# The bias of an expert layer as one more row of its second matrix, and the next norm's sums inside the layer's loop

## What was changed

The second bias `b2` of each expert is loaded as row 97 of the staging tile of the second matrix (into both of its chunks) and split with it; the hidden values get a 97th row that GpSimd fills once with the scale (high part) and zero (low part). The matmuls of the first chunk contract over 97 rows, those of the second over 96 as before. The load of `b2` to all partitions, its scaling and `add_b2` go. VectorE and TensorE no longer wait for the bias loads at the stage's start. After the first expert of an image, VectorE takes `bn_stats` of the image before it, and after the loop of the last one; `norm_statistics` is given these sums and skips its own pass. Arguments of `feed_forward` that only other stages had used are removed with their branches, which changes no instruction here.

```diff
-def split_weights(nc, tag, W1, W2, E, F, w1, w2, scale1):
+def split_weights(nc, tag, W1, W2, E, F, w1, w2, scale1, b2=None):
 ...
+    KB = HK if b2 is None else HK + 1
+    nload = 2 + HC if b2 is None else 2 + 2 * HC
 ...
-        s2 = sb(tag + "s2", [HK, 2, HC, C], F32)
+        s2 = sb(tag + "s2", [KB, 2, HC, C], F32)
 ...
-                    sp.dma_start(s2[:, e % 2, c, :], W2[e, HK * c:HK * c + HK, :]).then_inc(loaded[e % 2], 16)
+                    sp.dma_start(s2[0:HK, e % 2, c, :], W2[e, HK * c:HK * c + HK, :]).then_inc(loaded[e % 2], 16)
+                    if b2 is not None:
+                        sp.dma_start(s2[HK:KB, e % 2, c, :], b2[e:e + 1, :]).then_inc(loaded[e % 2], 16)
 ...
-def feed_forward(nc, S, tag, W1, b1, W2, b2, E, F, x_d=None, scale1=None, out=None, add_x=True):
+def feed_forward(nc, S, tag, W1, b1, W2, b2, E, F):
 ...
-    with nc.sbuf_tensor(tag + "w1", [CK, 2, 2, E, F], F16) as w1, nc.sbuf_tensor(tag + "w2", [HK, 2, E, HC, C], F16) as w2, ExitStack() as ctx:
-        split_weights(nc, tag, W1, W2, E, F, w1, w2, scale1)
+    with nc.sbuf_tensor(tag + "w1", [CK, 2, 2, E, F], F16) as w1, nc.sbuf_tensor(tag + "w2", [HK + 1, 2, E, HC, C], F16) as w2, ExitStack() as ctx:
+        split_weights(nc, tag, W1, W2, E, F, w1, w2, None, b2)
 ...
-        b2r = sb(tag + "b2", [TR, E, C], F32)
 ...
-        gT = sb(tag + "gT", [HK, 2, 2, HC, NT * TR], F16)
+        gT = sb(tag + "gT", [HK + 1, 2, 2, HC, NT * TR], F16)
 ...
-            sp.dma_start(b2r[:, :, :], bass.AP(tensor=b2.tensor, offset=b2.offset, ap=[[0, TR], [C, E], [1, C]])).then_inc(m["loads"], 16)
 ...
+        @block.gpsimd
+        def _(pool):
+            nc.gpsimd.memset(gT[HK:HK + 1, 0, :, :, :], X_UP).then_inc(m["ones_set"], 1)
+            nc.gpsimd.memset(gT[HK:HK + 1, 1, :, :, :], 0.0).then_inc(m["ones_set"], 1)
 
         @block.scalar
         def _(act):
-            act.wait_ge(m["loads"], reached(16 * nload))
+            act.wait_ge(m["loads"], reached(16 * E))
 ...
-                    nc.scalar.activation(gT[:, 0, q, c, :], g[:, bank, :], ACT.Copy, scale=X_UP).then_inc(m["gh_ready"], 1)
+                    nc.scalar.activation(gT[0:HK, 0, q, c, :], g[:, bank, :], ACT.Copy, scale=X_UP).then_inc(m["gh_ready"], 1)
 ...
         @block.tensor
         def _(pe):
-            pe.wait_ge(m["loads"], reached(16 * nload))
+            pe.wait_ge(m["ones_set"], reached(2))
 ...
                     for c in range(HC):
+                        K = HK + 1 if c == 0 else HK
                         for gp, wp in PARTS:
-                            last = nc.tensor.matmul(psY[0:TR, q, t // 2, C * (t % 2):C * (t % 2) + C], gT[:, gp, q, c, TR * t:TR * t + TR], w2[:, wp, e, c, :],
+                            last = nc.tensor.matmul(psY[0:TR, q, t // 2, C * (t % 2):C * (t % 2) + C], gT[0:K, gp, q, c, TR * t:TR * t + TR], w2[0:K, wp, e, c, :],
 ...
         @block.vector
         def _(dve):
-            dve.wait_ge(m["loads"], reached(16 * nload))
-
-            nc.vector.tensor_scalar(b2r[:, :, :], b2r[:, :, :], 1 / DOWN, None, ALU.mult).then_inc(m["down"], 1)
 ...
-            def prepare(b, p, before):
+            def prepare(b, p):
 ...
                 h = S.h[:, bass.ds(b * NT, NT), :]
 ...
+                nc.vector.tensor_tensor(acc[:, p, :, :], h, x[:, :, :], ALU.add).then_inc(m["acc_set"], 1)
+
+            def statistics(b):
+                dve.wait_ge(m["acc_part"], reached(b * E + E))
                 for t in range(NT):
-                    ins = nc.vector.scalar_tensor_tensor(acc[:, p, t, :], b2r[:, e, :], gate(b, t, e), acc[:, p, t, :], ALU.mult, ALU.add)
-                ins.then_inc(m["b2_in"], 1)
+                    ix = bass.ds(b * NT + t, 1)
+                    nc.vector.bn_stats(S.bnh[:, ix, :].rearrange("p a s -> p (a s)"), S.h[:, ix, :].rearrange("p a c -> p (a c)"))
 ...
                     if e == 0:
-                        dve.wait_ge(m["b2_in"], reached(b * E + E))
+                        dve.wait_ge(m["acc_set"], reached(b + 1))
 ...
-                    if e == 0 and nxt and E > 1:
-                        prepare(b + 1, 1 - p, before)
-                    if nxt:
-                        add_b2(b + 1, 1 - p, e)
+                    if e == 0 and not begin:
+                        statistics(b - 1)
+                    if e == 0 and nxt:
+                        prepare(b + 1, 1 - p)
 
-            prepare(0, 0, 0)
+            prepare(0, 0)
             x_low(0, 0)
             hidden_low(0, 0, 0)
-            for e in range(E):
-                add_b2(0, 0, e)
-            with dve.Fori(0, B // 2 - 1) as i:
-                image_at(i * 2, 0, True, i)
-                image_at(i * 2 + 1, 1, True, i + 1)
-            image_at(B - 2, 0, True, B // 2 - 1)
-            image_at(B - 1, 1, False, 0)
+            image_at(0, 0, True, True)
+            image_at(1, 1, True)
+            with dve.Fori(1, B // 2 - 1) as i:
+                image_at(i * 2, 0, True)
+                image_at(i * 2 + 1, 1, True)
+            image_at(B - 2, 0, True)
+            image_at(B - 1, 1, False)
+            statistics(B - 1)
 ...
-            feed_forward(nc, S, "f0", w[L + "w1"], w[L + "b1"], w[L + "w2"], w[L + "b2"], 4, 192)
-        norm_statistics(nc, S, "n2", rms=True)
+            with nc.sbuf_tensor("bn1", [TR, NTILE, 6], F32) as S.bnh:
+                feed_forward(nc, S, "f0", w[L + "w1"], w[L + "b1"], w[L + "w2"], w[L + "b2"], 4, 192)
+                norm_statistics(nc, S, "n2", rms=True, stats=S.bnh)
```

More of the change, by code:

```diff
@@ L1538, in _ @@
             for e in range(E):
-                act.wait_ge(loaded[e % 2], reached((e // 2 + 1) * (2 + HC) * 16))
+                act.wait_ge(loaded[e % 2], reached((e // 2 + 1) * nload * 16))
                 if scale1 is not None:
@@ L1547, in _ @@
             if scale1 is not None:
-                dve.wait_ge(loaded[0], reached((2 + HC) * 16))
+                dve.wait_ge(loaded[0], reached(nload * 16))
                 dve.wait_ge(nw_in, reached(16))
@@ L1557, in _ @@
                 nc.vector.scalar_tensor_tensor(w2[:, 1, e, :, :], s2[:, e % 2, :, :], W_UP, w2[:, 0, e, :, :], ALU.mult, ALU.subtract).then_inc(low, 1)
-def feed_forward(nc, S, tag, W1, b1, W2, b2, E, F, x_d=None, scale1=None, out=None, add_x=True):
-    gated = E > 1
+def feed_forward(nc, S, tag, W1, b1, W2, b2, E, F):
     HK = 128 if F % 128 == 0 else CK
     HC = F // HK
-    with nc.sbuf_tensor(tag + "w1", [CK, 2, 2, E, F], F16) as w1, nc.sbuf_tensor(tag + "w2", [HK, 2, E, HC, C], F16) as w2, ExitStack() as ctx:
-        split_weights(nc, tag, W1, W2, E, F, w1, w2, scale1)
+    with nc.sbuf_tensor(tag + "w1", [CK, 2, 2, E, F], F16) as w1, nc.sbuf_tensor(tag + "w2", [HK + 1, 2, E, HC, C], F16) as w2, ExitStack() as ctx:
+        split_weights(nc, tag, W1, W2, E, F, w1, w2, None, b2)
         sb, ps, sem, new_block = alloc(nc, ctx)
         b1c = sb(tag + "b1", [HK, E, HC], F32)
-        b2r = sb(tag + "b2", [TR, E, C], F32)
-        if not gated:
-            x5 = sb(tag + "x5", [TR, NT, C], F32)
         x = sb(tag + "x", [TR, NT, C], F32)
         xT = sb(tag + "xT", [CK, 2, 2, 2, NT * TR], F16)
-        gT = sb(tag + "gT", [HK, 2, 2, HC, NT * TR], F16)
+        gT = sb(tag + "gT", [HK + 1, 2, 2, HC, NT * TR], F16)
         g = sb(tag + "g", [HK, 2, NT * TR], F32)
@@ L1581, in feed_forward @@
         psY = ps(tag + "psY", [128, 2, 2, 512], F32)
-        names = ("loads x_ready tr_done xh_ready xt_ready h_ready gelu_done gh_ready g_ready y_ready acc_part xin acc_set b2_in down").split()
+        names = ("loads x_ready tr_done xh_ready xt_ready h_ready gelu_done gh_ready g_ready y_ready acc_part acc_set down ones_set").split()
         m = {n: sem(tag + n) for n in names}
-        stored = [sem(f"{tag}stored{p}") for p in range(2)]
         block = new_block()
-        nload = E + 1
         TU = min(2, E - 1)
@@ L1632, in hidden @@
                 q = (pn * E + en) % 2
-                if p or e > 1 or E == 1 and e:
+                if p or e > 1:
                     act.wait_ge(m["y_ready"], reached(b * E + (e - 1)))
@@ L1705, in image @@
                         transpose_x(b + 1, 1 - p)
-                    if E == 1 or e + 1 == E and not nxt:
+                    if e + 1 == E and not nxt:
                         second(b, p, e)
-                        if nxt:
-                            first(b, p, e + 1)
                     else:
@@ L1720, in _ @@
         def _(dve):
-            dve.wait_ge(m["loads"], reached(16 * nload))
-            nc.vector.tensor_scalar(b2r[:, :, :], b2r[:, :, :], 1 / DOWN, None, ALU.mult).then_inc(m["down"], 1)
-            if gated:
-                nc.vector.tensor_scalar(S.gate[:, :, 0:E], S.gate[:, :, 0:E], DOWN, None, ALU.mult).then_inc(m["down"], 1)
-            dve.wait_ge(m["down"], reached(2 if gated else 1))
+            nc.vector.tensor_scalar(S.gate[:, :, 0:E], S.gate[:, :, 0:E], DOWN, None, ALU.mult).then_inc(m["down"], 1)
```

(51 more changed lines are left out.)

## What the kernel has to compute

```python
def _L0_ffn_ref(x, router_w, router_b, w1, b1, w2, b2):
    logits = jnp.einsum('bsd,de->bse', x, router_w) + router_b
    idx = jnp.argmax(jax.nn.softmax(logits, axis=-1), axis=-1)
    dispatch = jax.nn.one_hot(idx, 4, dtype=x.dtype)
    h = jnp.einsum('bsd,edh->besh', x, w1) + b1[None, :, None, :]
    h = jax.nn.gelu(h, approximate=False)
    y = jnp.einsum('besh,ehd->besd', h, w2) + b2[None, :, None, :]
    return jnp.einsum('besd,bse->bsd', y, dispatch) + x

h = jnp.concatenate([_L0_tok_ref(...), txt], axis=1)
h = h + _L0_attn_ref(_layernorm(h), ...)
h = h + _L0_ffn_ref(_layernorm(h), ...)      # the change acts here
h = h + _L1_attn_ref(_layernorm(h), ...)     # and on the sums of this norm
h = h + _L1_ffn_ref(_layernorm(h), ...)
```

## The kernel as it stood

| | |
|---|---|
| median of 3 runs | 4902.64 us (4899.73 to 4902.69) |
| profiled execution, time | 4897.22 us |
| its span | 4895.5 us |
| busy over the span | PE 3433.1 us (70%), DVE 3390.5 us (69%), ACT 2512.6 us (51%), POOL 1958.7 us (40%) |
| expert stage, 2242 to 2711 us of the span (469 us) | PE 412.12 us, DVE 424.57 us, ACT 256.63 us, POOL 0; granted TensorE clock 0.99 |
| 2711 to 2742 us (31 us) | DVE 28.90 us, PE 0 |

### Profiler output for the unedited kernel

How to read it: one execution, slowest core, us unless ns; L and a number is a source line. 1 busy time by engine, 2 the same in 40 slices (tenths; PEclk the granted TensorE clock), 3 DMA queues, 4 the chain that set the end, 5 groups by cost and what they waited for, 6 DMA issues and landing times. The chain is left out here.

```text
span 4895.5 us, 93858 instructions
## 1 busy us (share of the span) xinstructions
PE 3433.1 (70%) x26250; PEld 2320.3 (47%) x26251; DVE 3390.5 (69%) x9167; ACT 2512.6 (51%) x5568; POOL 1958.7 (40%) x2716
## 2 busy tenths in 40 slices
PE   8959455555555554486888389898899969830998
PEld 7835222223322322336888245555555538510787
DVE  4558899999999999746999456556555548531454
ACT  0001566666666666234555266666666646411554
POOL 0010667667666667300000043344334327237233
PEclk9965555555555555557999599999999989755999
DMA  4400000000000000300000155555555531222111
GB/s 89 84 13 0 7 9 9 9 9 9 10 10 9 9 9 11 107 4 13 0 0 0 49 174 169 177 169 176 173 170 176 164 112 45 74 66 82 42 50 37
DMA packets 357943, 309.24 MB, mean 63 GB/s; under 512 B 137206, under 2 KB 346795, under 8 KB 357858
## 3 DMA queue, kind: packets, MB, share of 16 engines
q1 hardware_dynamic: 346146, 294.42, 20.5%
q0 software_dynamic: 11712, 13.78, 0.9%
HBM read 146.79 MB, written 162.72 MB: 63 GB/s over the span
## 5 line engine op out<-in xcount | busy, mean ns | idle before, releaser
L681 POOL TENSOR_SCALAR e_bits<-e_bits,c 128x274 int32<-128x274 int32 x384 | 482.7, 1273 | 0.0
L690 POOL TENSOR_SCALAR probs<-e_bits,gfac 128x274 f16<-128x274 f32 x864 | 447.0, 517 | 63.9 <-issue 0.2
L747 PE MATMUL psS<-k,q 16*128 16x274 f16 x768 | 156.7, 404 | 448.1 <-DVE e_bits L944 448.1
L944 DVE SCALAR_TENSOR_TENSOR e_bits<-psS,bias,t 128x274 int32<-128x274 f32 x864 | 394.6, 494 | 0.1
L847 ACT ACTIVATE t<-psS,bias 128x274 int32<-128x274 f32 x864 | 380.3, 486 | 15.6
L844 ACT ACTIVATE bias<-mx,fbias 128x2 f32<-128x2 f32 (+1 forms) x480 | 142.1, 296 | 461.0 <-DVE mx L930 458.9
L930 DVE TENSOR_REDUCE mx<-psS 128x2 f32<-128x548 f32 (+1 forms) x480 | 320.4, 668 | 66.2 <-PE psS L747 64.4
L2931 DVE CUSTOM_DVE_ANT_0 rs<-rpsS,rbias 128x274 f32<-128x274 f32 x576 | 233.1, 438 | 184.2 <-issue 176.8
L2539 PE MATMUL rpsA<-rxs,rw 128*128 128x274 f16 (+1 forms) x1920 | 339.5, 289 | 29.4 <-DVE rxs L2906 14.4
L2492 POOL TENSOR_TENSOR rnm<-rmx,rminus 128x2 f32<-128x2 f32 (+1 forms) x320 | 62.1, 194 | 730.9 <-DVE rmx L2931 632.4
L2497 POOL TENSOR_TENSOR rs<-rs,rrden 128x548 f32<-128x548 f32 (+1 forms) x320 | 322.5, 1008 | 11.7 <-DVE rrden L2936 8.3
(11 more groups left out here) (444 smaller groups left out, 8950.7 us busy)
## 6 DMA issues: line engine op xcount, KB each, us to landing
rel_scratch<-rpos SPq DMA_DIRECT2D x256, 401.0 KB, 3.2
rbias<-rel_scratch SPq DMA_DIRECT2D x256, 274.0 KB, 3.3
patches<-in_x SPq DMA_DIRECT2D x448, 42.0 KB
ctx_scratch<-ctxs SPq DMA_DIRECT2D x96, 137.0 KB, 2.1
cin<-ctx_scratch SPq DMA_DIRECT2D x32, 411.0 KB, 3.2
rel_scratch<-rpos SPq DMA_DIRECT2D x64, 200.5 KB, 2.7
sorted_scratch<-l1zero SPq DMA_DIRECT2D x90, 98.0 KB, 1.8
f2xs<-sorted_scratch SPq DMA_DIRECT2D x45, 196.0 KB, 2.5
```

The costliest lines, as they stand in the source:

```text
L681: last = nc.gpsimd.tensor_scalar(e[:, p, t, :], e[:, p, t, :], S.c1[:, :], 2.0 ** 23, ALU.mult, ALU.max)
L690: last = nc.gpsimd.tensor_scalar(pr[:, p, t, 0:N], ef[:, p, t, :], g[:, p, t:t + 1], PROB_BIAS, ALU.mult, ALU.add)
L944: last = nc.vector.scalar_tensor_tensor(e[:, p, 2 * j + i, :], psS[:, slot, i, 0:N], b2[:, slot, i:i + 1], t16[:, slot, i, :], ALU.add, AL ...
```

## On the chip

Change in run time: -1.1%.

The changed kernel takes 4844.62 us (median of 4 runs, 4840.57 to 4850.93), the kernel before 4901.18 us beside it: a ratio of 0.9887 with a 95% interval of 0.987 to 0.9904, so 56.6 us less. The profiled execution has a span of 4840.7 us (4895.5 before).

A forecast was written before the change was run, and what follows sets the result against it. The prediction took TensorE, held up by VectorE, to pace the loop: 4902.6 - 24.8 (pass) - 28 (loop) - 3 (start) = 4847 us, range 4830 to 4868.

The forecast's parts named there:

- The pass behind the loop: Behind the loop: VectorE's 25.61 us pass over 96 tiles goes, 0.80 us returns behind the last image; -24.8 us.
- the transposes come later and only part of the wait goes: In the loop: 0.80 us of sums ahead of the preparation leave part of the 1.07 us low-hidden-part wait.
- The loop: Images inside the loop: 14.40 us each falls to some 13.5 us, -0.9 x 31 = -28 us.
- TensorE's own pace: Per image: four experts at 2.92 us plus about half a microsecond of transposes; this floor gives -68 us at most.
- The wait that was left: Last accumulation, every second image: TensorE's 0.80 us wait has no bias addition ahead in its step, so it stays.
- The start: Stage start: twelve first bias additions and their load wait go, eight small loads delay split weights; about -3 us.
- The rival of the 97th row: Loop matmuls: 97 rows could cost TensorE double, about 80 ns on each of 1152, +92 us, 4939 us; slower 0.03.

## Review

### Why the total was right, and which of its terms was not

**The main cause.** The 56.6 us come from the bias leaving VectorE. It was 4.26 us of VectorE's work in each image, and it stood ahead of what TensorE waited for. In the kernel before, VectorE adds a bias (L1771) and only then computes the low hidden part (L1737) for which TensorE is waiting (1.07 us in this image):

```profile
2460.50 1.07 DVE L1771 SCALAR_TENSOR_TENSOR f0acc<-f0b,gate,f0acc 92x192 f32<-92x192 f32 x3 [0.15 <-DVE f0acc L1762]
...
2461.50 0.79 DVE L1737 SCALAR_TENSOR_TENSOR f0gT<-f0g,f0gT 96x276 f16<-96x276 f32 x2
```

TensorE's waits over the stage, groups by line, of the kernel before and then with the bias row alone (the sums still in a pass of their own behind the loop):

```profile
L1697 PE MATMUL f0psY<-f0w,f0gT 96*92 96x192 f16 x2304 | 236.0, 248 | 44.9 <-DVE f0gT L1737 32.7 <-DVE h L1789 12.1
L1682 PE MATMUL f0psH<-f0xT,f0w 96*96 96x276 f16 x1536 | 226.4, 284 | 8.4 <-DVE f0xT L1730 8.4
```

```profile
L1681 PE MATMUL f0psY<-f0w,f0gT 97*92 97x192 f16 (+1 forms) x2304 | 236.4, 247 | 13.0 <-DVE h L1751 12.0 <-DVE f0gT L1715 1.1
L1665 PE MATMUL f0psH<-f0xT,f0w 96*96 96x276 f16 x1536 | 224.1, 282 | 1.5 <-DVE f0xT L1708 1.5
```

The waits for the low hidden part (`f0gT`) fall from 32.7 to 1.1 us, those for the low part of the input (`f0xT`) from 8.4 to 1.5 us, 38.5 us together. With the bias row alone the kernel took 4843.57 us against 4900.89 us before: as much as the full change, 4844.62 us. An image of the loop fell from 14.40 to 12.88 us, 45.7 us over 30 images; the start, up to the second image's preparation, gave 7.1 us more.

**The pass behind the loop: right as a term, and given back.** The prediction took 24.8 us off for the 96 sums that no longer follow the loop; the end of the stage shrank by 25.08 us. But where the sums stand in the loop, behind the first expert and ahead of the next image's preparation, they cost nearly all of it again: an image takes 13.68 us with them and 12.88 us without, on average 0.81 us for 0.80 us of sums, 24.2 us over 30 images. The prediction named this ("the transposes come later and only part of the wait goes") and had it inside its 13.5 us, without a price of its own; so it did not see that this half of the change earned next to nothing. The sums alone, with the bias left on VectorE, made the kernel 0.15% slower (4909.4 us): most images took 15.18 us instead of 14.40 us, which gives back the 25 us, and about 15 us more went into six stretches in which TensorE's clock fell. Moved behind the third expert, where VectorE waits for ScalarE and TensorE needs nothing from it soon, they are free: 12.91 us an image and 4818.86 us for the whole kernel.

**The loop: direction right, size too large.** The prediction had 13.5 us an image and 28 us in all; measured were 13.68 us and 21.46 + 1.48 = 22.9 us. The step that was mis-sized is TensorE's own pace. The prediction took 2.92 us an expert from the last image, with half a microsecond for the transposes, 12.2 us. Images in which TensorE waited nowhere for `h`, with the sums moved or left out, took 12.40 us: there one expert follows the other after 3.00 and 3.07 us, with 0.15 to 0.23 us in which TensorE's weight load waits for nothing that the trace shows but issue; only in the last two images is it 2.90 to 2.94 us, in the changed kernel as before, and from there the prediction took its pace. What makes the last two images faster stays open. Those 0.2 us an image are as large as the miss, 13.68 for 13.5 us; that they are the whole of it was not tried.

**The wait that was left: right.** TensorE waits 0.80 us for the last accumulation, which writes `h`, in every second image. The prediction left it in its sum, and it stayed: 12.1 us in all before, 12.0 us after.

**The start: too small.** The prediction gave it 3 us; from the gates to the second image's preparation it was 5.34 us. VectorE no longer waits for the bias loads, so the first preparation starts 5.72 us earlier after the gates, and the split of the weights, with its eight more loads, took only 0.7 us longer (14.87 for 14.19 us from the gates to its last operation). The first image itself took 0.4 us longer (14.57 for 14.19 us). With the bias row alone this image took 12.83 us: there the granted clock of TensorE reached 1.00 by 2246 us, 7 us after its first matmul, and in the changed kernel only by 2256 us, 15 us after it. The prediction had no such term.

**Why the total fits.** That the sum came within 2.4 us of the measured 4844.62 us is in part luck: the loop gave 5 us less than predicted, the start 2.3 us more, and the pass 0.3 us more. The parts of the stage sum up to -53.4 us in the two profiles, and the medians of the runs differ by 56.6 us. The profiled spans differ by 54.8 us: ahead of the stage the profile after is 2.6 us later, behind it 4.0 us shorter. The remaining 1.8 us lie within the runs of the changed kernel, which spread over 10 us.

**The rival of the 97th row: not there.** The prediction's way to slower was a matmul over 97 rows at double cost. The groups by line of the changed kernel, shapes kept apart, matmuls and weight loads of the second product:

```profile
L1681 PE MATMUL f0psY<-f0w,f0gT 97*92 97x192 f16 x1152 | 163.2, 250 | 17.3 <-DVE h L1751 12.0 <-DVE f0gT L1715 3.6
L1681 PE MATMUL f0psY<-f0w,f0gT 96*92 96x192 f16 x1152 | 159.5, 246 | 0.0
L1681 PEld LDWEIGHTS f0psY<-f0w,f0gT 96*92 96x92 f16 x1152 | 111.4, 122 | 0.0
L1681 PEld LDWEIGHTS f0psY<-f0w,f0gT 97*92 97x92 f16 x1152 | 110.2, 122 | 43.4 <-issue 24.5 <-DVE h L1751 14.9 <-DVE f0gT L1715 3.4
```

250 and 246 ns, and 122 ns for either weight load; and in the last two images one expert follows the other as fast as before (2.90 to 2.94 us), with 97 rows as with 96. The Trainium skill, page "TensorE: Matmul & The Clock Gate", section "LDWEIGHTS (loading the stationary operand)", says that a weight load's time goes by its columns and not by the rows of the contraction; the trace agrees: 92 columns take 122 ns with 97 rows as with 96.

### What to carry to other kernels

A vector bias can ride as one more row of a contraction that has rows to spare; it is worth what the vector engine's additions stood in front of, here 57 us, 46 of them in the loop. Work moved into a loop "because that engine has slack" is not free by that alone: ask what stands behind it on its engine and who waits for that. The same three operations cost 0.8 us an image ahead of the next image's preparation and nothing two experts later.

### What the runs showed of the hardware that was not expected

**The clock fell in a loop that waited a little more.** With the sums alone added, the granted clock of TensorE, 1.00 in every 15 us window from 2260 to 2680 us both before and after the change, fell six times for a stretch (the lowest window of each shows 0.77 to 0.89, a part of it at the lower level of 1.2 GHz: from 2354 to 2359 us every window of 1 us shows 0.50). What TensorE did before them: waits of about 1.4 us for the low hidden part and 0.80 us for `h`, 12.57 us busy in the 15 us before one such fall. Six matmuls then took 1.19 us in place of 0.69 us. Without these falls the loop would have taken 15.18 us an image, not 15.69. In the loop before the change, with waits of 1.07 and 0.80 us, it did not fall. But most images of the loop with the sums alone have the same waits and no fall, so what set off these six stays open.

**GpSimd's fills beside VectorE.** In the changed kernel GpSimd fills the constant row while VectorE scales the gates and prepares the first image; the timeline of its start, POOL and DVE:

```profile
2238.44 1.01 POOL L1601 MEMSET f0gT<- 1x1104 f16 x1 [20.02 <-POOLq L69]
2238.48 1.18 DVE L1703 TENSOR_SCALAR gate<-gate 92x384 f32<-92x384 f32 x1 [1.80 <-PEq L69]
2239.39 1.23 POOL L1602 MEMSET f0gT<- 1x1104 f16 x1
2239.70 1.61 DVE L1726 TENSOR_SCALAR f0x<-h 92x192 f32<-92x192 f32 x3
```

The same VectorE operations took 0.35 and 0.96 us before, with GpSimd idle: about 1.5 us more now, at the start only. The Trainium skill, page "SBUF — State Buffer", section "Who interferes with whom", says that GpSimd and VectorE share a port pair, which some forms of VectorE's operations, `tensor_scalar` among them, can take, and that the one which comes first holds it for its whole instruction. The trace is in line with it: the operation that had taken 0.35 us ended 0.2 us after the fill that started 0.04 us ahead of it. That the fills are the cause is read from the trace; no run shows it apart.
